# Block 0's repeated rows and four of its layer-0 chunks made on chip from 58 rows; layer 1's weights in three loads

**Profiler page.** One profiled execution on the slowest core, in us unless ns is written; L12 is line 12 of the kernel. 1 busy time (PEld: TensorE's weight loads), 2 busy tenths in 40 slices (PEclk: granted clock), 3 DMA queues, 4 the chain that ended last, 5 costly groups with the idle time before them and its releaser, 6 DMA issues.

```text
span 2034.8 us, 19288 instructions
## 1 busy us (share of the span) xinstructions
PE 2012.9 (99%) x6050; PEld 812.5 (40%) x6050; DVE 1773.4 (87%) x1118; ACT 539.0 (26%) x547; POOL 1.3 (0%) x6
## 2 busy tenths in 40 slices
PE   7999999999999999999999999999999999999998
PEld 2344333443334443344433344433444333443343
DVE  6988988889888889888898888998888988889887
ACT  1321233311333213332123331133321233311332
POOL 0000000000000000000000000000000000000000
PEclk8999999999999999999999999999999999999999
DMA  8968766678666687666786666876668866678610
GB/s 200 202 143 181 171 146 145 146 159 190 143 144 145 145 189 166 142 145 146 167 183 142 147 144 148 191 158 142 147 144 175 175 145 144 148 154 191 150 32 0
DMA packets 98552, 309.03 MB, mean 152 GB/s; under 512 B 19252, under 2 KB 19252, under 8 KB 98408
## 3 DMA queue, kind: packets, MB, share of 16 engines
q1 hardware_dynamic: 97400, 307.71, 69.2%
q10 hardware_dynamic: 1136, 1.12, 0.2%
HBM read 308.74 MB, written 0.01 MB: 152 GB/s over the span
## 4 chain that ended last, share of the span: by engine, by line
PE 96%; DVE 2%; issue 0%; ACT 0%; DVEq 0%; ACTq 0%
PE acc L369 67%; PE acc L408 26%; PE acc L363 3%; DVE prod L239 1%; DVE x_bc L212 1%; DVE prod L245 0%; DVE sum L286 0%; ACT prev L460 0%; PE acc_y L449 0%; DVE x_rot L227 0%; DVE x_seed L348 0%; ACT pool L495 0%; DVE prod L243 0%; DVEq L257 0%; ACTq L483 0%
## 5 line engine op out<-in xcount | busy, mean ns | idle before, releaser
L239 DVE TENSOR_TENSOR prod<-prev,x_bc 128x2048 f32<-128x2048 f32 x512 | 1139.0, 2287 | 7.1 <-PE acc L369 7.1
L369 PE MATMUL acc<-prod,w_sb 128*128 128x512 f32 x2432 | 1053.1, 594 | 2.4 <-DVE prod L239 2.3
L369 PEld LDWEIGHTS acc<-prod,w_sb 128*128 128x128 f32 x2432 | 459.1, 190 | 594.2 <-issue 573.5
L408 PE MATMUL acc<-prod,w_sb 128*64 128x512 f32 x2560 | 556.8, 593 | 2.0 <-ACT res L490 1.9
L245 DVE TENSOR_TENSOR prod<-prev,x_bc 128x1024 f32<-128x1024 f32 x224 | 265.5, 1221 | 231.5 <-ACT prev L460 230.5
L369 PE MATMUL acc<-x_rot,w_sb 117*128 117x512 f32 (+1 forms) x768 | 338.7, 596 | 8.7 <-DVE x_rot L227 8.7
L408 PEld LDWEIGHTS acc<-prod,w_sb 128*64 128x64 f32 x2560 | 180.8, 137 | 374.0 <-issue 333.8
L460 ACT ACTIVATE prev<-acc,bias 64x1024 f32<-64x1024 f32 x128 | 142.0, 1109 | 545.6 <-PE acc L369 544.8
L465 ACT ACTIVATE prev<-acc,bias 32x1024 f32<-32x1024 f32 x256 | 283.2, 1106 | 4.0
L227 DVE TENSOR_TENSOR x_rot<-x_rot,x_rep 117x1024 f32<-117x1024 f32 (+1 forms) x192 | 221.1, 1222 | 8.8 <-DMA x_rot<-x 8.8
L369 PEld LDWEIGHTS acc<-x_rot,w_sb 117*128 117x128 f32 (+1 forms) x768 | 146.2, 191 | 196.2 <-issue 182.7
(11 more groups left out here) (20 smaller groups left out, 49.9 us busy)
## 6 DMA issues: line engine op xcount, KB each, us to landing
x_bc<-x SPq DMA_DIRECT2D x310, 256.0 KB, 10.7
x_bc<-x SPq DMA_DIRECT2D x155, 512.0 KB, 18.7
x_rot<-x SPq DMA_DIRECT2D x192, 312.0 KB
x_rot<-x SPq DMA_DIRECT2D x192, 156.0 KB
x_bc<-x SPq DMA_DIRECT2D x124, 128.0 KB, 6.6
x_rep<-x SPq DMA_DIRECT2D x64, 192.0 KB
x_rep_s<-x SPq DMA_DIRECT2D x64, 128.0 KB, 22.0
x_rot_s<-x SPq DMA_DIRECT2D x64, 128.0 KB, 22.1
```

What stands on the lines that cost most here:

```text
L239: mul = nc.vector.tensor_tensor(prod[:, s:s + w, :], twice, x_bc[:, u, t:t + w, :], ALU.mult)
L369: mm = nc.tensor.matmul(acc[:, h, :], w, rhs[:, BANK * h:BANK * h + BANK], start=start, stop=stop)
L408: mm = nc.tensor.matmul(acc2[HALF * h:HALF * h + HALF, :], w2_sb[:, ORDER[pos], :], prod[:, pos % RING, BANK * h:BANK * h + BANK], start=( ...
```

**Timings so far.**

| what | value |
|---|---|
| median of 3 runs | 2036.53 us (2036.04 to 2037.37) |
| the profiled execution's own time | 2036.55 us |
| its span | 2034.8 us |
| busy share of the span: PE, DVE, ACT | 99%, 87%, 26% |
| granted TensorE clock from 8 to 16, and from 16 to 24 us | 0.75, 0.61 of full speed |
| layer-0 weights, mirrored ones (ScalarE's queue) | 448 KB each |
| x_rot loads of block 0 before its chunks 0 and 1 are complete | 6 of 156 KB, 2 of 28 KB |
| x_rot loads of its chunks 2 to 5 | 6 of 312 KB |
| layer-1 weights (w1), issued at 11.43 us | 1280 KB, 19.9 us to landing |
| last of ScalarE's small loads (wl_col), issued | 8.55 us |

**Task.**

```python
for i, f in enumerate([128, 128, 128]):
    h = prev.shape[1]                       # 39, then 64, 64
    Wr = Ws[i].reshape(h, 39, f)
    z = relu(einsum('bhk,bmk,hmf->bfk', prev, x0, Wr) + bs[i][None, :, None])
    results.append(z[:, :f // 2])
    prev = z[:, f // 2:]
y = sum(concatenate(results, axis=1), axis=-1) @ W_lin
```

**Change tried.** Only block 0 and the start of the program are touched. 58 rows of x (the 39 and their first 19 again) are loaded twice, into partitions 0 to 57 and 64 to 121 (x_all). GpSimd writes integer distances, VectorE compares them with a constant to get 0/1 matrices (one_hot), and TensorE multiplies these with x_all: one gather gives the 117 repeated rows, which ScalarE copies to x_rep, and four gathers give the rotated rows of chunks 2 to 5, which VectorE multiplies directly out of PSUM (tiles acc1 and spare). Chunks 0 and 1 and the split chunk are loaded as before, but come last in the order of layer 0. Six shuffles of block 0 now stand between the last layer-0 product and `products1_seeded`; in it, three of the later ones take other places and one more stands in it. The layer-1 weights come in three loads with a semaphore each: chunk 19, chunks 0 to 6, chunks 7 to 18. ScalarE's first activation is issued ahead of the x_seed loads, and the small loads come after its copy.

```diff
--- before.py
+++ after.py
@@ -44,6 +44,10 @@
...
+    ON_CHIP = range(2, C0)
+    WRAP = M + D - 1
+    W1_PARTS = [(CH - 1, CH), (0, 7), (7, CH - 1)]
+    GATHERS = 1 + len(ON_CHIP)
@@ -77,6 +81,10 @@
 
         w0m_sb = prod[:, RING - 1, 0:(C0 + 1) * F].rearrange("p (c f) -> p c f", f=F)
 
+        x_all = prod[:, 0, :]
+        distance = prod[:, 1, 0:GATHERS * DPC * M]
+        one_hot = prod[:, 2, 0:GATHERS * DPC * M].rearrange("p (n j) -> p n j", n=GATHERS)
+
...
+        spare = ps("spare", [P, NH, BANK])
 
 
@@ -142,17 +157,22 @@
                     src = rows_of(i, IC + D - 2, [[NB, QUAD], [NB, 2], [1, BANK]], BANK * h)
                     sp.dma_start(x_rot_s[rows, :], src).then_inc(split_loaded, 16)
 
+            def load_rot(i, g):
+
+                c0, c1 = X0_GROUPS[g]
+                for d in range(DPC):
+                    src = rows_of(i, DPC * c0 + d, [[NB, M], [DPC * NB, c1 - c0], [1, NB]])
+                    sp.dma_start(x_rot[M * d:M * d + M, c0:c1, :], src).then_inc(rot_loaded[g], 16)
+                if g < 2:
+                    src = x[i, D - 2 + g:D - 2 + g + IC, :]
+                    sp.dma_start(x_rot[DPC * M:DPC * M + IC, g, :], src).then_inc(rot_loaded[g], 16)
+
             def load_pairs(i):
 
                 for r, n in ((0, 48), (48, 48), (96, ROWS0[0] - 96)):
                     sp.dma_start(x_rep[r:r + n, :], x[i, r % M:r % M + n, :]).then_inc(rep_loaded, 16)
-                for g, (c0, c1) in enumerate(X0_GROUPS):
-                    for d in range(DPC):
-                        src = rows_of(i, DPC * c0 + d, [[NB, M], [DPC * NB, c1 - c0], [1, NB]])
-                        sp.dma_start(x_rot[M * d:M * d + M, c0:c1, :], src).then_inc(rot_loaded[g], 16)
-                    if g < 2:
-                        src = x[i, D - 2 + g:D - 2 + g + IC, :]
-                        sp.dma_start(x_rot[DPC * M:DPC * M + IC, g, :], src).then_inc(rot_loaded[g], 16)
+                for g in range(len(X0_GROUPS)):
+                    load_rot(i, g)
 
...
+            for g in range(2):
+                sp.dma_start(x_all[HALF * g:HALF * g + WRAP, :], x[0, 0:WRAP, :]).then_inc(x_all_loaded, 16)
+            sp.dma_start(x_rep[DPC * M:DPC * M + IC, :], x[0, 0:IC, :]).then_inc(rep_loaded, 16)
+            for g in range(2):
+                load_rot(0, g)
             load_split(0)
-            load_pairs(0)
-            sp.dma_start(w1_sb[:], w1).then_inc(w1_loaded, 16)
+            for n, (c0, c1) in enumerate(W1_PARTS):
+                sp.dma_start(w1_sb[:, c0:c1, :], w1[:, c0:c1, :]).then_inc(w1_loaded[n], 16)
             sp.dma_start(w2_sb[:], w2).then_inc(w2_loaded, 16)
-            sp.wait_ge(split_used, 1)
             sp.wait_ge(acc0_full, 1)
             load_split(1)
             load_pairs(1)
@@ -217,16 +241,24 @@
                 dve.wait_ge(split_loaded, i * (32 * NH) + 32 * NH)
                 nc.vector.tensor_tensor(x_rot_s[:], x_rot_s[:], x_rep_s[:], ALU.mult).then_inc(prod0_ready, 1)
 
-            def products0(i, seeds=()):
-
-                dve.wait_ge(rep_loaded, i * (16 * 3) + 16 * 3)
+            def product0(c, rot):
+
+                nc.vector.tensor_tensor(x_rot[0:ROWS0[c], c, :], rot, x_rep[0:ROWS0[c], :],
+                                        ALU.mult).then_inc(prod0_ready, 1)
+
+            def product0_made(n, rot):
+
+                dve.wait_ge(rot_made, n + 1)
+                product0(ON_CHIP[n], rot[0:DPC * M, :, :].rearrange("p h n -> p (h n)"))
+
+            def products0(i):
+
+                dve.wait_ge(rep_loaded, i * (16 * 3) + 16)
                 for g, (c0, c1) in enumerate(X0_GROUPS):
-                    dve.wait_ge(rot_loaded[g], i * (16 * ROT_LOADS[g]) + 16 * ROT_LOADS[g])
+                    before = 1 if g < 2 else 0
+                    dve.wait_ge(rot_loaded[g], i * (16 * ROT_LOADS[g]) + before * (16 * ROT_LOADS[g]))
                     for c in range(c0, c1):
-                        r = x_rot[0:ROWS0[c], c, :]
-                        nc.vector.tensor_tensor(r, r, x_rep[0:ROWS0[c], :], ALU.mult).then_inc(prod0_ready, 1)
-                        if c < len(seeds):
-                            seed(seeds[c])
+                        product0(c, x_rot[0:ROWS0[c], c, :])
 
...
             def products1_seeded():
 
                 spread = {0: 1, 1: 2, 2: 4, 3: 6, 4: 8, 5: 10, 6: 12}
-                late = {2: (6,), 3: (7, 8), 4: (T2,)}
+                late = {2: (5, 6), 3: (7,), 4: (8, T2)}
                 for n, (pos, w) in enumerate(RUNS):
                     if n in spread:
                         dve.wait_ge(seed_spread, spread[n])
@@ -299,15 +331,28 @@
             nc.vector.memset(ones[:], 1.0).then_inc(ones_ready, 1)
             nc.vector.memset(res2[:], 0.0).then_inc(res2_cleared, 1)
             dve.sem_inc(sum01_ready, 2)
+            dve.wait_ge(distance_ready, 2)
+            for g in range(2):
+                k = slice(HALF * g, HALF * g + HALF)
+                nc.vector.tensor_scalar(one_hot[k, :, :].rearrange("p n j -> p (n j)"), distance[k, :],
+                                        float(HALF * g), None, ALU.is_equal).then_inc(one_hot_ready, 1)
             dve.wait_ge(w0_loaded, 32)
             nc.vector.memset(w0m_sb[0:M, 0, :], 0.0).then_inc(w0_cleared, 1)
             dve.wait_ge(w0_cleared, 1)
             nc.vector.tensor_tensor(w0_sb[:], w0_sb[:], w0m_sb, ALU.add).then_inc(w0_ready, 1)
+            dve.wait_ge(rep_copied, 1)
+            product0_made(0, spare)
+            product0_made(1, acc1)
+            product0_made(2, spare)
+            product0_made(3, acc1)
+            dve.wait_ge(rep_loaded, 16)
+            for c in range(2):
+                dve.wait_ge(rot_loaded[c], 16 * ROT_LOADS[c])
+                product0(c, x_rot[0:ROWS0[c], c, :])
             product_split(0)
             dve.wait_ge(seed_loaded, 16 * 2 * QPT)
-            products0(0, [T1, 0, 1, 2, 3])
-            seed(4)
-            seed(5)
+            for t in (T1, 0, 1, 2, 3, 4):
+                seed(t)
             products1_seeded()
             channel_sum2(0)
             product_split(1)
@@ -349,6 +394,13 @@
 
         @block.gpsimd
         def _(pool):
+            nc.gpsimd.iota(distance[:, 0:DPC * M], [[0, DPC], [-1, M]], base=0, channel_multiplier=1,
+                           allow_small_or_imprecise_dtypes=True).then_inc(distance_ready, 1)
+            pool.wait_ge(distance_ready, 1)
+            nc.gpsimd.iota(distance[:, DPC * M:], [[-DPC, len(ON_CHIP)], [-1, DPC], [-1, M]],
+                           base=-DPC * ON_CHIP[0], channel_multiplier=1,
+                           allow_small_or_imprecise_dtypes=True).then_inc(distance_ready, 1)
+            pool.wait_ge(distance_ready, 2)
             nc.gpsimd.memset(x_seed[:], 0.0).then_inc(seed_cleared, 1)
             pool.wait_ge(seed_cleared, 1)
             pool.wait_ge(w2_loaded, 16)
@@ -373,6 +425,36 @@
 
                 for _ in range(n):
                     nc.tensor.matmul(acc_y[:], res2[:, 0:P], res2[:], start=True, stop=True)
+
+            def gather(acc, n):
+
+                for h in range(NH):
+                    k = slice(HALF * h, HALF * h + WRAP)
+                    mm = nc.tensor.matmul(acc[0:DPC * M, h, :], one_hot[k, n, :], x_all[k, BANK * h:BANK * h + BANK],
+                                          start=True, stop=True)
+                return mm
+
+            def layer0_first():
+                pe.wait_ge(one_hot_ready, 2)
+                pe.wait_ge(x_all_loaded, 32)
+                gather(acc1, 0).then_inc(rep_made, 1)
+                gather(spare, 1).then_inc(rot_made, 1)
+                keep_warm(1)
+                pe.wait_ge(rep_copied, 1)
+                gather(acc1, 2).then_inc(rot_made, 1)
+                keep_warm(1)
+                pe.wait_ge(prod0_ready, 1)
+                gather(spare, 3).then_inc(rot_made, 1)
+                pe.wait_ge(w0_ready, 1)
+                for n, c in enumerate([*ON_CHIP, 0, 1]):
+                    pe.wait_ge(prod0_ready, n + 1)
+                    full(acc0, w0_sb[0:ROWS0[c], c, :], x_rot[0:ROWS0[c], c, :], n == 0, False)
+                    if n == 0:
+                        pe.wait_ge(prod0_ready, 2)
+                        gather(acc1, 4).then_inc(rot_made, 1)
+                pe.wait_ge(prod0_ready, C0 + 1)
+                split(acc0, w0_sb[:, C0, :], [x_rot_s[0:HALF, :], x_rot_s[HALF:P, :]],
+                      False, True).then_inc(acc0_full, 1)
 
...
-            def layer1(i, runs, phase=0, ahead=True):
+            def layer1(i, runs, phase=0, ahead=True, load=False):
                 pe.wait_ge(res01_ready, i * 2 + 1)
                 for pos, c in enumerate(ORDER):
+                    for n, (c0, _) in enumerate(W1_PARTS):
+                        if load and c == c0:
+                            pe.wait_ge(w1_loaded[n], 16)
                     pe.wait_ge(prod_ready, runs + RUN_OF[pos] + 1)
                     s = (phase + pos) % RING
```

(27 more changed lines are left out.)

**Effect.** The edit cost 0.6% of the run time.

| kernel | median | runs | ratio to the kernel before (95% interval) | span of the profiled run |
|---|---|---|---|---|
| before | 2036.28 us | 4 (2035.89 to 2037.37) | | 2034.8 us |
| changed | 2048.48 us | 4 (2046.78 to 2050.29) | 1.006 (1.0044 to 1.0075) | 2046.2 us |

A forecast was written before the change was run, and what follows sets the result against it. Loads and VectorE were taken to bound the start, TensorE without gaps only from 54.50 us. Layer 1 starting 8.5 us earlier, less 1.3 for an extra shuffle, gave about 7.2 us gained: 2029.2 us, range 2025 to 2033.

The forecast's parts named there:

- the gathered chunks: Block 0, layer 0: chunks 2 to 5 need no x_rot load; their last product was put at 13 to 16 us.
- The sum for layer 0: Block 0: chunks 0 and 1 end near 17 to 18 us, split chunk near 20, layer 0 near 21, before 34.
- the forecast 7.2: Whole kernel: layer 1 of block 0 starts 8.5 us earlier, less 1.3 for one more shuffle, about 7.2 us gained.
- nothing behind the start of TensorE's stretch without gaps would take the gain back: Behind 54.50 us: nothing should take the gain back, as block 1's loads are asked for earlier too; no loss.
- The six shuffles no longer hidden in waits: Block 0, ahead of layer 1: six VectorE shuffles at 1.3 us each no longer hide in waits, ending near 28 us.
- The extra shuffle: From layer 1's first product to TensorE's bound: VectorE sets the pace, one more shuffle costs 1.3 us.
- The fear that ScalarE's small loads, issued later, would hold the first evacuation: Block 0: late small loads and cold gathers delay the first evacuation to about 36 us; kernel 2039 us; slower had chance 0.05.

**Why the prediction was wrong.**

It forecast 2029.2 us, 7.2 us faster; measured were 12.2 us slower.

**The main cause: the load of x_all takes 22 us, because two of the 16 DMA engines carry it.** The changed kernel gathers rows from x_all, 58 rows loaded twice. This is the step that failed: the forecast said that the gathered chunks "need only x_all, the one-hot matrices and the clock" and put their last product at 13 to 16 us. It had no term for how long x_all takes, and by its place at the head of the queue took it for early. It landed at 23.2 us, TensorE idled 18.1 us for it, and the last gathered product started at 34.63 us. With each 58-row load cut into 48 and 10 rows, and nothing else changed, x_all landed at 9.14 us, the span fell by 14.0 us (2046.2 to 2032.2), and the kernel took 2033.93 us against 2037.70 of the kernel before, ratio 0.9987 (0.9978 to 0.9997). So the 58-row form of two loads turns a small gain into a loss of 0.6%.

What the form does is shown by three more readings. In the changed kernel from 23.5 to 30 us, when the loads behind x_all were still coming in, SyncE's queue kept 13.1% of 16 DMA engines busy, 2.1 of them; with the rows loaded 29 and 29, it kept 6.4% busy, 1.02 engines, x_all landed at 30.6 us, and the kernel took 2055.35 us. The loads ran on two engines, and on one. The third reading is the steps of the semaphore that counts x_all's landing: apart from those made at issue, 4 for the two 58-row loads (14.75, 14.95, 22.28 and 23.21 us), 4 for the four loads of 29 rows, one each, and 52 for the 48-and-10 form, which is 2 x 26. The same record shows 14 engines ahead and two behind in the changed kernel: the first load of layer-1 weights stepped 14 times up to 16.22 us and twice more at 27.21 and 27.93. If each engine of a load makes one step, as the shares of 2.1 and 1.02 engines bear out for the first two forms, 58 rows ran on 2 engines and 29 rows on 1, and a load of 48 and one of 10 rows made 26 engines' steps together. That these are 16 and 10 is an estimate: the first load of layer-1 weights made 16 steps and none at issue, and with 48 and 10 rows only the 10-row loads had a step at issue (1.73 and 2.54 us). How the number of engines follows from any other row count was not shown.

Contention with the other queue was a smaller part. With ScalarE's loads held until x_all had landed, and the 58 rows kept, it landed at 18.5 us: 4.7 of the 22 us were the other queue's. Two engines at the 25 GB/s each that they reached after 23.5 us would take about 9.5 us for the 475 KB, an estimate; the remaining 8 us or so go with the other engines being in use by SyncE's own loads (DMA share 0.90 from 2 to 18 us), and no run took those away.

**The sum for layer 0 left out TensorE's work besides the gathers.** The forecast counted gathers of 1 to 2 us and products of 1.22, and let layer 0 end 1 us behind the split chunk's product, near 21 us, as if TensorE kept up with the products. With x_all's rows cut into 48 and 10, TensorE's records from 9 to 31 us, in order of line, operation, tiles, count, busy us and mean ns, are:

```profile
L422 PE MATMUL acc<-x_rot,w_sb 117*128 117x512 f32 (+1 forms) x24 | 10.8, 601 | 0.0
L434 PE MATMUL acc<-prod 58*117 58x512 f32 x12 | 4.3, 798 | 4.0 <-DMA prod<-x 4.0
L428 PE MATMUL acc_y<-res 128*128 128x512 f32 x6 | 3.7, 697 | 0.0
L434 PE MATMUL spare<-prod 58*117 58x512 f32 x8 | 3.1, 846 | 0.0
L416 PE MATMUL acc<-x_rot_s,w_sb 64*128 64x512 f32 x4 | 1.1, 641 | 0.0
```

From the first gather at 9.28 us TensorE did not idle. The five gathers, 2.06, 1.71 and three times 1.05 us, the warming between them, 2.4 us, and the first chunk, which stands ahead of the fifth gather, 1.9 us, brought the last gathered product to 20.58 us, not 13 to 16. Five chunks and the split one were then still to come, and layer 0 ended at 30.4 us, 5.7 us behind the split chunk's product (24.68) and not 1. Two paths from there ended close together:

```profile
30.49 2.24 ACT L544 ACTIVATE prev<-acc,bias 64x1024 f32<-64x1024 f32 x2 [18.09 <-PE acc L416]
...
30.70 1.34 DVE L237 STREAM_SHUFFLE x_bc<-x_seed 128x1024 f32<-128x1024 f32 x1
...
32.82 1.38 DVE L276 TENSOR_TENSOR prod<-prev,x_bc 64x512 f32<-64x512 f32 x2 [0.77 <-DVE x_bc L237]
```

VectorE's six shuffles ended at 32.04 us and the first evacuation, behind TensorE, at 32.73, and the first layer-1 product started at 32.82, not 28. So most of these 4.8 us, which are the missing part of the forecast 7.2, came through both paths from the late gathered products; TensorE's lag behind VectorE added only the last 0.7. Leaving out the warming moved the end of layer 0 to 28.8 us, the start of TensorE's stretch without gaps by another 1.64 us and the ratio to 0.9971 (0.996 to 0.9982).

**Right or nearly so.** The forecast said that nothing behind the start of TensorE's stretch without gaps would take the gain back. That start came 11.5 us later in the changed kernel and 2.54 us earlier with the 48 and 10 rows (54.50 - 51.96), and the spans differ by 11.4 and 2.6 us. The six shuffles no longer hidden in waits took 7.4 us with the 48 and 10 rows (24.60 to 32.04), where about 8 were forecast. The extra shuffle cost what was forecast: with the 48 and 10 rows layer 1 starts 3.83 us earlier than before (36.65 - 32.82) and TensorE's stretch 2.54 us, 1.29 us less; 1.3 were forecast. The fear that ScalarE's small loads, issued later, would hold the first evacuation did not come true: in the changed kernel the last was issued at 28.82 us and landed 4.8 us later, while the evacuation started at 44.54, right behind TensorE; with the 48 and 10 rows it was issued at 14.76, landed at 25.3, and the evacuation started at 30.49.

Two of the forecast's figures do not quite add up, and nothing hangs on it: 36.65 - 28 is 8.65 and not 8.5, and small loads issued some 4 us after 8.55 with 14.3 us to landing come near 27, so that the evacuation would have ended near 29, not 28.

**What to carry to other kernels.**

Before a transfer is put at the head of a critical chain, look at its row count, not only its bytes: here two loads of 58 rows of 4 KB took 22 us where the same bytes as 48 and 10 rows took 7.1, and the share of busy DMA engines on a quiet stretch shows how many a load really runs on (13.1% of 16, 2.1 engines, with 58 rows; 6.4%, 1.02 engines, with 29). Data made on chip in place of a load is paid for in engine time: here 1.9 MB less to load bought, in the 48-and-10 form, 2.5 us and not the 7.2 forecast. The data to gather from was there only at 9.1 us, and five gathers and the warming between them put 9.3 us (6.9 + 2.4) on the engine that had to run the consumers as well.

**What the runs showed of the hardware that I had not expected.**

- The rate at which few engines move a load was not one number. Two DMA engines moved 25 GB/s each with the other 14 nearly idle (DMA share 0.17; 0.34 MB in 6.5 us over 2.1 engines), and one alone, with the 29-row form, 22 GB/s (0.08 MB in 3.5 us over 1.02). With ScalarE's loads held, and SyncE's queue alone keeping the 16 engines at a share of 0.90, x_all's two made 13.7 GB/s each, and 10.8 of x_all's data with the second queue beside them (475 KB in 22.0 us, halved).
- Behind a load on few engines the issuing queue itself was held up. In the changed kernel the issue of one load of weights took 4.46 us; with 48 and 10 rows the same issue took 0.43. In the timeline, first of the changed kernel and then of the one with 48 and 10 rows:

```profile
15.44 4.46 SPq L197 DMA_DIRECT2D w_sb<-w  x1
```

```profile
10.65 0.43 SPq L198 DMA_DIRECT2D w_sb<-w  x1
```

- TensorE's pace was the slow one at the first gathers, and it had been slow ahead of the wait for x_all already. In the changed kernel the four warming matmuls ahead of them took 3.78 us, 0.95 us each, and six of the same form behind layer 0 took 2.84, 0.47 each. The first gathers took 2.06 and 1.71 us, later ones 1.05, alike behind a wait of 18.1 us and, with the 48 and 10 rows, of 4.0. The kernel before has ten such matmuls at its start, in 6.40 us: 0.85 us from one to the next at first and 0.43 from 5.08 us on. Whether more of them would have made the gathers faster no run shows. Without the warming steps between the gathers the granted clock read 0.80 from 9 to 24 us, made up of 0.50 from 9 to 14 us and 1.00 from 15 on, and the third gather, from 13.45 to 15.10 us, was slow too, at 1.64 us. In the changed kernel and in the one with 48 and 10 rows the column reads 1.00 though their first gathers were as slow; their slow gathers are known from the durations alone. (Columns as in the busy times above; this is the kernel without the warming.)

```profile
9.00:24.00 15.00, 14.31 (x36) 5.47 (x37) 8.82 (x10) 1.02 (x1) 0.00 (x0) 0.80 1.02 205
```
